# Plain fp32 products in the second attention of a two-layer kernel, and scatters from a ring of staged rows

## The chip, the cores and the metric

The kernel runs on one core of a Trainium2 chip, in one launch. The metric is the time of an execution on the device in microseconds; the median over runs is compared.

## What is computed

Two layers are applied to `x`, 8 sequences of 256 tokens, 256 wide, all in fp32. In each layer `x = x + s * g`: `s` is an attention of the layer-normed `x`, and `g` the SiLU of a mixture of experts of the same `x`. The change lies in the second layer's attention (16 heads, 128 wide, 64 slots per head) and in what feeds its mixture of experts (16 experts, 4 per token):

```python
q = rope((hs @ Wq.T).reshape(B, T, H, DK)); k = rope((hs @ Wk.T).reshape(B, T, H, DK))
v = (hs @ Wv.T).reshape(B, T, H, DV)
s = clip(hs @ Ws1.T @ Ws2.T + bs2, -CLAMP, CLAMP)
z = cumlogsumexp(s, axis=2); es = exp(s); enz = exp(-z)
A = where(mask, einsum('bhtd,bhjd->bhtj', q, k) * scale, 0.0)
qv = softmax(enz * einsum('bhtj,bhjm->bhtm', A, es), axis=-1)
W2 = where(mask, einsum('bhtm,bhjm->bhtj', qv * enz, es), 0.0)
o = einsum('bhtj,bhjd->bhtd', W2, v)
o_n = o * rsqrt(mean(o * o) + EPS) * g_norm_weight
s_out = (o_n * silu(hs @ Wg.T)) @ Wo.T
```

## The kernel before

The kernel is written out engine by engine. TensorE (PE) does products and transposes, VectorE (DVE) and ScalarE (ACT) read its results out of PSUM, GpSimd (POOL) does elementwise work in SBUF and issues indirect DMAs, SyncE (SP) issues the other DMAs. Each engine works through its own list in order; semaphore counts tie the lists together.

The first layer comes first: its attention in four turns, then its experts block by block, then a stage that combines expert outputs and shared expert, token tile by token tile. Then the second attention runs, sequence by sequence (`t` from 0 to 7), and within a sequence over 8 pairs of heads (`pp`). It is software-pipelined: in the step of pair `pp`, the engines prepare the next pair ("ahead": QK and VG products, slot scores, running sum), work on this one ("now") and finish the one before ("behind": gating, transposing, projecting). The step crosses sequences, so the first QK of sequence `t + 1` is in the last steps of `t`. Sequence 0 and sequence 7 are written out; sequences 1 to 6 are a loop on PE, ACT and DVE. POOL's and SP's lists are written out in full. The second mixture of experts follows.

**Split products.** The heavy products (`queries_keys`, called QK here; `values_gates`, VG; `project`; `running_sum`) take fp32r operands. Each operand is split into an upper part (the value cast to fp32r) and a lower part (value minus upper), and a product is the sum of three: upper by upper, upper by lower, lower by upper (`TERMS`). ACT makes the upper parts (`upper_qk`, `upper_vg`, `upper_wo`, one more copy in `exp_scores`, one of the transposed outputs); POOL and DVE make the lower parts: POOL `lower_qk` (L1661) for both heads, `lower_vg` (L1665) for the even head and `lower_es` (L1673), DVE `lower_vg` (L1542) for the odd head, `lower_og` (L1547), `lower_wo` (L1553), and `lower_x` once per sequence. The weights are split again for every sequence.

**Order of a pair on PE** (`pair`): scores of the pair (L1309), slot scores of the next pair, QK of the next even head (L1269), slots_read (L1295 to L1297), VG of that head (L1282), transposes of the gated outputs (L1344), running sum (L1252, L1255), QK of the next odd head, projection of the pair before (L1355), transposes of qe (L1325), half of VG of the odd head, slots_write (L1290), the other half, mix_values. QK has one bank of PSUM, so each QK waits until DVE has rotated the one before (`rot_s_ready`, L1526).

**Order of a pair on DVE**: two masked copies (L1538), clipping (L1594), `lower_wo`, gating (`gated`, L1580, after POOL's RMS step L1680 to L1685), softmax over slots (L1602, L1606, L1609), rotation of the even head (L1526), `lower_og`, gates, `lower_vg`, rotation of the odd head, a sum, two masked copies, a reciprocal (L1630), gates; in some steps norm work of the next sequence and, in sequence 0, the routing of the experts.

**Scatters.** The normed rows go to the experts' input `xg1` by indirect DMAs from POOL, 64 in all: 128 rows for one of four choices. They read `norm1.xn`, the buffer of the sequence's normed rows. In sequences 1 to 7, pairs 1 to 4, two are issued per pair. The rows of sequence 0 are normed again at the end of sequence 7, and scattered there, eight in pairs 6 and 7. DVE waits for a sequence's scatters before it overwrites `norm1.xn`. SP stores the normed rows to DRAM (`xn1`) as well.

Of the kernel before, what the change touches and what calls it, by code (L numbers as in the profile page):

```python
# [73 lines left out]
RINGX, RINGY = 4, 3  # L74
# [27 lines left out]
def build(nc, A, out, phases=3):  # L102
    with ExitStack() as ctx:
# [28 lines left out]
        tri_r, ones_r = sb("tri_r", [P, P], F32R), sb("ones_r", [P, P], F32R)  # L132
# [10 lines left out]
        SPLIT1 = 2 * (KC * SEQ + 2 * 2 * KC * DK + 2 * D + 2 * SEQ + SEQ)  # L143
        with nc.sbuf_tensor("split", [P, SPLIT1], F32R) as split:
            pass
# [4 lines left out]
        used = {"attention": 0, "blocks": 0, "stay": 0, "slots": SPLIT1, "experts": 0, "route1": S_AT}  # L150
# [26 lines left out]

        def part(at, *shape):
            n = int(np.prod(shape))
            names = "abcd"[:len(shape)]  # L180
            return split[:, at:at + n].rearrange(f"p ({' '.join(names)}) -> p {' '.join(names)}",
                                                 **dict(zip(names, shape)))


        x1_split = part(0, 2, KC, SEQ)
        w_qk = part(2 * KC * SEQ, 2, 2 * KC * DK)
        w_vg = part(2 * KC * SEQ + 4 * KC * DK, 2, 2 * KC * DK)
        at1 = 2 * KC * SEQ + 8 * KC * DK
        w_out = part(at1, 2, 2, D)
        og_split = part(at1 + 4 * D, 2, 2, SEQ)  # L190
        es_split = part(at1 + 4 * D + 4 * SEQ, 2, SEQ)
        TERMS = ((0, 0), (0, 1), (1, 0))

# [81 lines left out]
        BLOCKS_AT = SPLIT1 + 2 * 512 + 32  # L277
        used["blocks"] = BLOCKS_AT
        NORM0_WORDS = KC * CH + CT * 10
        assert BLOCKS_AT > 2 * KC * CH + HPQ * KC * CH  # L280
# [38 lines left out]
        class Route:  # L319
# [147 lines left out]
            def pool_scatter(self, pool, rows, c, k, src):  # L467

                pool.indirect_dma_start(out=rows, out_offset=bass.IndirectOffsetOnAxis(ap=self.index[:, k, c:c + 1], axis=0),  # L469
                                        in_=src, in_offset=None).then_inc(self.scattered.sem, 16)  # L470
# [476 lines left out]
        def act_blocks0(act):  # L947
# [55 lines left out]
            act_slots(act, 0, "before")  # L1003
# [6 lines left out]
        def dve_blocks0(dve):  # L1010
# [94 lines left out]
            dve_slots(dve, 0, None, "before")  # L1105
# [68 lines left out]
        qeT = carve("slots", SEQ)  # L1174
        okmax, oksum, rs, ssq, ms, rstd1, comb = (carve("slots", ST, 2) for _ in range(7))
        og = carve("slots", 2, ST, DK)
        assert used["slots"] <= S_AT - 256
# [5 lines left out]
        xn1_stored = sem("xn1_stored")  # L1183
        squares = og
# [5 lines left out]
        og_turned, out1_done = count("og_turned", PAIR1), count("out1_done", 1)  # L1190
# [11 lines left out]
        es_lower = count("es_lower", PAIR1)  # L1202
        rot_c_ready, qk_ready, qe_ready = count("rot_c_ready", NH1), count("qk_ready", NH1), count("qe_ready", PAIR1)
        x1_upper, x1_lower = count("x1_upper", 1), count("x1_lower", 1)
        qk_upper, qk_lower, vg_upper, vg_lower = (count(n, NH1) for n in ("qk_upper", "qk_lower", "vg_upper", "vg_lower"))
        og_upper, wo_upper, wo_lower = count("og_upper", PAIR1), count("wo_upper", PAIR1), count("wo_lower", PAIR1)
# [13 lines left out]
        def steps(pp, part):  # L1220

            stays = part != "last"
            return stays or pp < LAST - 1, stays or pp < LAST, pp >= 0 and (stays or pp <= LAST), pp >= 1
# [5 lines left out]
        def pe_slots(pe, t, part, beside=False):  # L1229
# [19 lines left out]
            def running_sum(pp):  # L1249
                pe.wait_ge(es_lower.sem, es_lower.at(t, pp + 1))  # L1250
                for n in range(2):
                    pe.matmul(ps[:, 0, SEQ:2 * SEQ], tri_r[:, :], es_split[:, n, :], start=n == 0, stop=False,  # L1252
                              skip_group_check=True)
                for n in range(2):
                    last = pe.matmul(ps[:, 0, SEQ + P:2 * SEQ], ones_r[:, :], es_split[:, n, 0:P], start=False, stop=n == 1,  # L1255
                                     skip_group_check=True)
                last.then_inc(cum_done.sem, 1)

            def queries_keys(h):
                if h % NH1 == 0:  # L1260
                    pe.wait_ge(x1_lower.sem, x1_lower.at(t, h // NH1 + 1))
                pe.wait_ge(qk_lower.sem, qk_lower.at(t, h + 1))
                if h:
                    pe.wait_ge(rot_s_ready.sem, rot_s_ready.at(t, h))
                for which in range(2):
                    for n, (wp, xp) in enumerate(TERMS):
                        for kc in range(KC):
                            at = (which * KC + kc) * P
                            last = pe.matmul(ps[:, 2, which * SEQ:(which + 1) * SEQ], w_qk[:, wp, at:at + P],  # L1269
                                             x1_split[:, xp, kc, :], start=n == 0 and kc == 0,  # L1270
                                             stop=n == len(TERMS) - 1 and kc == KC - 1)
                last.then_inc(qk_done.sem, 1)

            def values_gates(h, tiles=range(ST)):
                if 0 in tiles:
                    pe.wait_ge(vg_lower.sem, vg_lower.at(t, h + 1))
                    if h:
                        pe.wait_ge(gate_ready.sem, gate_ready.at(t, h))
                for c in tiles:
                    for n, (wp, xp) in enumerate(TERMS):  # L1280
                        for kc in range(KC):
                            last = pe.matmul(ps[:, 3, c * 2 * DK:(c + 1) * 2 * DK], x1_split[:, xp, kc, c * P:(c + 1) * P],  # L1282
                                             w_vg[:, wp, kc * 2 * DK:(kc + 1) * 2 * DK], start=n == 0 and kc == 0,
                                             stop=n == len(TERMS) - 1 and kc == KC - 1)
                if ST - 1 in tiles:
                    last.then_inc(vg_done.sem, 1)
# [60 lines left out]
            def project(pp):  # L1347
                pe.wait_ge(wo_lower.sem, wo_lower.at(t, pp + 1))
                pe.wait_ge(ogT_ready.sem, ogT_ready.at(t, pp + 1))
                for hh in range(2):  # L1350
                    h = 2 * pp + hh
                    for c in range(ST):
                        for n, (wp, gp) in enumerate(TERMS):

                            last = pe.matmul(ps[:, 7, c * D:(c + 1) * D], og_split[:, gp, hh, c * P:(c + 1) * P],  # L1355
                                             w_out[:, wp, hh, :], start=h == 0 and c == 0 and n == 0,
                                             stop=h == NH1 - 1 and n == len(TERMS) - 1, skip_group_check=True)
                if pp == PAIR1 - 1:
                    last.then_inc(out1_done.sem, 1)

            def pair(pp):
                _, ahead, now, behind = steps(pp, part)
# [56 lines left out]
        def act_slots(act, t, part, beside=False):  # L1419
            def next_tokens(turn):  # L1420
                if part != "before":
                    norm1.act_all(act, turn)
                act.wait_ge(norm1.xT_ready.sem, norm1.xT_ready.at(turn, KC))
                act.copy(x1_split[:, 0, :, :], norm1.xT).then_inc(x1_upper.sem, 1)

# [7 lines left out]
            def exp_scores(pp):  # L1433
                act.wait_ge(s_clipped.sem, s_clipped.at(t, pp + 1))
                act.activation(es_both[:, pp % 2, :], s_clip, ACT.Exp)
# [883 lines left out]
```

## Time and profile before

| | |
|---|---|
| time, median of 3 runs | 2118.66 us (2117.87 to 2124.27) |
| the profiled execution's own time | 2123.49 us |
| its span, first to last instruction | 2121.7 us |
| PE busy | 1905.0 us, 90% of the span |
| VectorE busy | 1417.6 us, 67% |
| ScalarE busy | 998.2 us, 47% |
| GpSimd busy | 1009.6 us, 48% |
| mean granted clock of TensorE | 0.956 |

Busy times are sums over the whole span, which holds stages with different limits. The granted clock is the share of full speed: 1 is 2.4 GHz, 0.5 is 1.2 GHz. A plain fp32 product stands in the trace as two matmul records, an fp32r product as one. Matmuls overlap, so the time of one in a row of them is read from start to start and not from its own duration.

### The profile page before, as it was taken

The page shows a single profiled execution, that of the slowest core. Times are in us where ns is not written, and L with a number is a line of the kernel's source. Part 1 is how long each engine was busy: PE and PEld are TensorE (multiplying, and loading weights), DVE is VectorE, ACT ScalarE, POOL GpSimd, SP SyncE. Part 2 cuts the span into 40 slices and gives each one's busy share as a digit, 9 for nine tenths or more (in the row PEclk, how much of TensorE's full clock was granted, in tenths as well). Part 3 has the DMA queues.
Part 4 walks back from the last instruction along what each step waited for, and adds up shares of the span by engine and source line. Part 5 has one row for each costly group of instructions (what it writes and reads, how often), then busy time and mean ns, then how long its engine had stood idle before and what let it go on. Part 6 is the DMA issues. An engine that isn't in the chain of part 4 may idle for free.

```text
span 2121.7 us, 38348 instructions
## 1 busy us (share of the span) xinstructions
PE 1905.0 (90%) x13358; PEld 1538.0 (72%) x13358; DVE 1417.6 (67%) x2947; ACT 998.2 (47%) x3170; POOL 1009.6 (48%) x1048
## 2 busy tenths in 40 slices
PE   6999999999996988889898898988998987999986
PEld 4767666756565878888888888888888886666654
DVE  5777777743365897777787777776877775333356
ACT  3656554633332544555455554554555543333322
POOL 2000001310164775777777777777787874000056
PEclk9999999999997998999999999999999998999999
DMA  9500000133411000000000000000000223233334
GB/s 337 185 1 2 1 2 17 52 100 94 154 59 65 1 6 1 11 16 2 16 11 11 16 1 16 11 6 16 6 16 11 77 70 120 92 95 93 93 117 128
DMA packets 73643, 112.88 MB, mean 53 GB/s; under 512 B 9248, under 2 KB 63648, under 8 KB 70784
## 3 DMA queue, kind: packets, MB, share of 16 engines
q1 hardware_dynamic: 64112, 84.28, 11.9%
q0 software_dynamic: 9216, 25.18, 3.7%
q8 instruction: 118, 1.93, 0.4%
q10 hardware_dynamic: 144, 1.05, 0.1%
q14 instruction: 53, 0.43, 0.1%
HBM read 62.77 MB, written 47.71 MB: 52 GB/s over the span
## 4 chain that ended last, share of the span: by engine, by line
PE 56%; DVE 18%; POOL 12%; issue 7%; ACT 4%; DMA 2%; DVEq 0%; POOLq 0%; SPq 0%; ACTq 0%
PE ps L1269 6%; PE ps L1355 5%; PE ps L1282 5%; PE ps L1762 4%; PE ps L607 4%; PE ps L591 3%; PE ps L626 3%; DVE work L1580 3%; POOL xg L469 3%; PE ps L1781 2%; PE ps L870 2%; POOL work L1957 2%; PE ps L1290 2%; POOL work L1682 2%; DVE work L1526 2%
## 5 line engine op out<-in xcount | busy, mean ns | idle before, releaser
L1269 PE MATMUL ps<-split 128*128 128x256 f32 x1536 | 226.9, 301 | 84.6 <-DVE work L1526 71.4
L1269 PEld LDWEIGHTS ps<-split 128*128 128x128 f32 x1536 | 208.0, 205 | 91.9 <-issue 77.5
L1282 PE MATMUL ps<-split 128*128 128x256 f32 x1536 | 238.5, 299 | 0.0
L1282 PEld LDWEIGHTS ps<-split 128*128 128x128 f32 x1536 | 202.4, 196 | 7.7
L1650 POOL TENSOR_TENSOR work<-work,rope 128x512 f32<-128x512 f32 x128 | 183.1, 1430 | 36.0 <-ACT work L1459 35.1
L1957 POOL DMA_INDIRECT work<-yg,work x64 | 62.6, 978 | 257.6 <-DMA yg<-work 237.1
L469 POOL DMA_INDIRECT xg<-work x96 | 95.3, 992 | 171.1 <-PE ps L597 155.9
L1661 POOL TENSOR_TENSOR split<-weights,split 128x512 fp32r<-128x512 f32 x128 | 165.4, 1293 | 10.5 <-ACT split L1442 10.5
L1656 POOL TENSOR_TENSOR work<-work 128x512 f32<-128x512 f32 x128 | 164.6, 1286 | 5.1
L710 ACT ACTIVATE work<-ps,work 128x128 f32<-128x128 f32 x256 | 95.2, 372 | 150.7 <-DVE work L809 148.8
L748 DVE COPY work<-ps 128x384 f32<-128x384 f32 x256 | 129.6, 547 | 8.9 <-PE ps L607 8.8
L1538 DVE TENSOR_TENSOR work<-ps,keep_w 128x384 f32<-128x384 f32 x128 | 65.4, 552 | 91.5 <-PE ps L1291 91.5
L1355 PE MATMUL ps<-split 128*128 128x256 f32 x768 | 120.3, 314 | 3.4 <-DVE split L1547 3.4
L712 ACT ACTIVATE work<-ps,work 128x256 f32<-128x256 f32 x256 | 122.2, 477 | 0.0
L1355 PEld LDWEIGHTS ps<-split 128*128 128x128 f32 x768 | 114.6, 225 | 4.2 <-issue 4.2
L1309 PE MATMUL ps<-work 64*128 64x256 f32 (+1 forms) x1024 | 102.1, 339 | 14.5 <-issue 13.1
L1894 DVE SCALAR_TENSOR_TENSOR work<-work,ps 128x176 f32<-128x176 f32 (+1 forms) x95 | 34.9, 367 | 116.7 <-ACT work L1845 116.7
L1630 DVE RECIPROCAL work<-ps 128x256 f32<-128x256 f32 x64 | 111.8, 1747 | 0.0
L241 POOL TENSOR_TENSOR work<-work,minus_half 128x2 f32<-128x2 f32 (+1 forms) x13 | 2.6, 201 | 229.2 <-DVE work L228 229.1
L1580 DVE SCALAR_TENSOR_TENSOR work<-ps,work 128x128 f32<-128x128 f32 x256 | 71.8, 342 | 59.5 <-POOL work L1685 59.4
L1665 POOL TENSOR_TENSOR split<-weights,split 128x512 fp32r<-128x512 f32 x63 | 81.1, 1287 | 63.2 <-ACT split L1455 63.2
L607 PE MATMUL ps<-ident,work 128*128 128x128 f32 x768 | 107.7, 276 | 3.6 <-DVE work L748 3.6
(235 smaller groups left out, 5047.3 us busy)
## 6 DMA issues: line engine op xcount, KB each, us to landing
work<-xg SPq DMA_DIRECT2D x118, 128.0 KB, 2.2
yg<-work SPq DMA_DIRECT2D x118, 128.0 KB, 1.7
xg<-work SPq DMA_DIRECT2D x6, 2048.0 KB, 17.4
weights<-in_w SPq DMA_DIRECT2D x8, 1024.0 KB, 9.5
weights<-in_f SPq DMA_DIRECT2D x8, 1024.0 KB, 4.9
weights<-in_f SPq DMA_DIRECT2D x1, 4864.0 KB, 17.5
weights<-in_wo SPq DMA_DIRECT2D x1, 2048.0 KB, 8.2
xn<-work SPq DMA_DIRECT2D x8, 256.0 KB, 2.1
```

The lines of the kernel that those rows point to most:

```text
L469: pool.indirect_dma_start(out=rows, out_offset=bass.IndirectOffsetOnAxis(ap=self.index[:, k, c:c + 1], axis=0), in_=src, in_offset=None).t ...
L607: last = pe.transpose(ps[:, 4 + hh, k * P:(k + 1) * P], prob[:, s % RING, hh, k * P:(k + 1) * P], ident[:, :])
L712: act.activation(pr[:, P:BLK], sc[:, 0:SEQ], ACT.Exp, bias=nmax[:, s % RING, 1, hh:hh + 1], accum_out=total[:, bb, 1, h:h + 1]).then_inc(e ...
L748: dve.tensor_copy(probT[:, s % 2, hh, :], ps[:, 4 + hh, 0:BLK]).then_inc(probT_ready.sem, 1)
L1269: last = pe.matmul(ps[:, 2, which * SEQ:(which + 1) * SEQ], w_qk[:, wp, at:at + P], x1_split[:, xp, kc, :], start=n == 0 and kc == 0, stop ...
L1282: last = pe.matmul(ps[:, 3, c * 2 * DK:(c + 1) * 2 * DK], x1_split[:, xp, kc, c * P:(c + 1) * P], w_vg[:, wp, kc * 2 * DK:(kc + 1) * 2 * D ...
L1355: last = pe.matmul(ps[:, 7, c * D:(c + 1) * D], og_split[:, gp, hh, c * P:(c + 1) * P], w_out[:, wp, hh, :], start=h == 0 and c == 0 and n ...
L1580: last = dve.scalar_tensor_tensor(og[:, hh, c, :], ps[:, 6, at:at + P], comb[:, c, hh:hh + 1], gate[:, (2 * pp + hh) % 4, c, :], ALU.mult, ...
L1630: dve.reciprocal(enz[:, n % 2, :, :].rearrange("p c n -> p (c n)"), ps[:, 0, SEQ:2 * SEQ])\
L1650: pool.tensor_tensor(qk[:, h % 4, :, :], raw[:, h % 2, :, :], rope[:, 0, :].unsqueeze(1).broadcast_to([P, 2, SEQ]), ALU.mult).then_inc(rot ...
L1656: pool.tensor_tensor(qk[:, h % 4, :, :], qk[:, h % 4, :, :], rot_s[:, h % 2, :, :], ALU.add)\
L1661: pool.tensor_tensor(w_qk[:, 1, :], w1(h, 0, 2 * KC * DK), w_qk[:, 0, :], ALU.subtract).then_inc(qk_lower.sem, 1)
```

## The change

1. The four split products become plain fp32 products on the operands themselves. `TERMS`, the tiles of split parts and every operation that made upper and lower parts of the QK, VG and projection operands and of `es` go. The factor `g_half`, which was applied to the projection weights, is applied in ACT's copy of the transposed outputs.
2. The scatters read a ring `xs` of four tiles of 128 rows. SP waits for its store of a sequence's normed rows in `xn1` and loads the two tiles back into the ring, each as soon as the tile four before it has been scattered. POOL issues the 64 scatters spread evenly over the 56 pairs of sequences 1 to 7, one per pair and two in every seventh. The rows of sequence 0 are not normed again; DVE no longer waits for scatters.
3. The waits of SP ahead of the expert weights, which overwrite the attention's weights, are now on the products themselves (`vg_done`, `out1_done`).

```diff
             def running_sum(pp):
-                pe.wait_ge(es_lower.sem, es_lower.at(t, pp + 1))
-                for n in range(2):
-                    pe.matmul(ps[:, 0, SEQ:2 * SEQ], tri_r[:, :], es_split[:, n, :], start=n == 0, stop=False,
-                              skip_group_check=True)
...
+                pe.wait_ge(es_ready.sem, es_ready.at(t, pp + 1))
+                pe.matmul(ps[:, 0, SEQ:2 * SEQ], keep_w[:, 0:P], es_both[:, pp % 2, 0:SEQ], start=True, stop=False,
+                          skip_group_check=True)
+                pe.matmul(ps[:, 0, SEQ + P:2 * SEQ], keep_w[:, P:2 * P], es_both[:, pp % 2, 0:P], start=False, stop=True,
+                          skip_group_check=True).then_inc(cum_done.sem, 1)
 
             def queries_keys(h):
                 if h % NH1 == 0:
-                    pe.wait_ge(x1_lower.sem, x1_lower.at(t, h // NH1 + 1))
-                pe.wait_ge(qk_lower.sem, qk_lower.at(t, h + 1))
+                    pe.wait_ge(norm1.xT_ready.sem, norm1.xT_ready.at(t, KC * (h // NH1 + 1)))
+                if h % 2 == 0:
+                    pe.wait_ge(w1_loaded[h // 2 % PAIR1], 16)
                 if h:
                     pe.wait_ge(rot_s_ready.sem, rot_s_ready.at(t, h))
                 for which in range(2):
-                    for n, (wp, xp) in enumerate(TERMS):
-                        for kc in range(KC):
-                            at = (which * KC + kc) * P
-                            last = pe.matmul(ps[:, 2, which * SEQ:(which + 1) * SEQ], w_qk[:, wp, at:at + P],
-                                             x1_split[:, xp, kc, :], start=n == 0 and kc == 0,
-                                             stop=n == len(TERMS) - 1 and kc == KC - 1)
+                    for kc in range(KC):
+                        last = pe.matmul(ps[:, 2, which * SEQ:(which + 1) * SEQ], w1(h, (which * KC + kc) * P, P),
+                                         xT[:, kc, :], start=kc == 0, stop=kc == KC - 1)
                 last.then_inc(qk_done.sem, 1)
...
-            def lower_qk(h):
-                pool.wait_ge(qk_upper.sem, qk_upper.at(t, h + 1))
-                pool.tensor_tensor(w_qk[:, 1, :], w1(h, 0, 2 * KC * DK), w_qk[:, 0, :], ALU.subtract).then_inc(qk_lower.sem, 1)
...
                 if behind:
-                    lower_wo(pp - 1)
                     gated(pp - 1)
...
-                    act.copy(og_split[:, 0, :, :].rearrange("p a b -> p (a b)"), ps[:, 1, :]).then_inc(og_upper.sem, 1)
+                    act.activation(ogT.rearrange("p a b -> p (a b)"), ps[:, 1, :], ACT.Copy, scale=g_half[:, 0:1])\
+                       .then_inc(ogT_ready.sem, 1)
...
                 sp.dma_start(xn1[t * SEQ:(t + 1) * SEQ, :].rearrange("(c p) d -> p c d", p=P), norm1.xn).then_inc(xn1_stored, 16)
+                sp.wait_ge(xn1_stored, 16 * (t + 1))
+                for c in range(ST * t, ST * t + ST):
+                    if c >= RINGS:
+                        sp.wait_ge(xs_scattered[c % RINGS], 16 * K1 * (c // RINGS))
+                    sp.dma_start(xs[:, c % RINGS, :], xn1[c * P:(c + 1) * P, :]).then_inc(xs_loaded[c % RINGS], 16)
...
-                    if t:
-                        scatter_rows(ST * t, pp, (1, 2, 3, 4))
...
+                    at, pairs = (t - 1) * PAIR1 + pp - 1, SEQ_END * PAIR1
+                    for n in range(at * TILES * K1 // pairs, (at + 1) * TILES * K1 // pairs):
+                        c, k = n // K1, n % K1
+                        if k == 0:
+                            pool.wait_ge(xs_loaded[c % RINGS], 16 * (c // RINGS + 1))
+                        route1.pool_scatter(pool, xg1[:, :], c, k, xs[:, c % RINGS, :], xs_scattered[c % RINGS])
```

`values_gates` and `project` change as `queries_keys` does: four products where twelve were.

## Rows read from the trace of the kernel before

**Rows 1.** The page: the span, and part 1, busy us of an engine.
```profile
span 2121.7 us, 38348 instructions
PE 1905.0 (90%) x13358; PEld 1538.0 (72%) x13358; DVE 1417.6 (67%) x2947; ACT 998.2 (47%) x3170; POOL 1009.6 (48%) x1048
```

**Rows 2.** Busy us by stretch: PE, PEld, DVE, ACT, POOL, clock, DMA share, GB/s.
```profile
656.00:686.00 30.00, 13.18 (x66) 11.91 (x65) 14.30 (x33) 8.79 (x21) 9.28 (x16) 0.65 0.24 84
686.00:863.00 177.00, 153.74 (x1186) 144.90 (x1187) 147.00 (x293) 85.05 (x233) 123.21 (x119) 0.91 0.01 3
863.00:1762.00 899.00, 803.38 (x6466) 754.93 (x6465) 677.94 (x1281) 474.89 (x1316) 698.34 (x707) 0.96 0.06 19
1762.00:1798.00 36.00, 23.68 (x144) 20.99 (x144) 15.53 (x33) 9.60 (x31) 17.70 (x21) 0.72 0.33 117
```

**Rows 3.** Groups by line, 863 to 1762: count, busy us, mean ns, idle before.
```profile
L1269 PE MATMUL ps<-split 128*128 128x256 f32 x1272 | 187.4, 300 | 64.8 <-DVE work L1526 64.8
...
L1661 POOL TENSOR_TENSOR split<-weights,split 128x512 fp32r<-128x512 f32 x106 | 137.0, 1293 | 6.5 <-ACT split L1442 6.5
...
L1542 DVE TENSOR_TENSOR split<-weights,split 128x512 fp32r<-128x512 f32 x53 | 69.2, 1306 | 2.6
L1665 POOL TENSOR_TENSOR split<-weights,split 128x512 fp32r<-128x512 f32 x53 | 68.2, 1287 | 57.7 <-ACT split L1455 57.7
...
L1553 DVE SCALAR_TENSOR_TENSOR split<-weights,g_half,split 128x512 fp32r<-128x512 f32 x53 | 39.7, 750 | 0.0
...
L1547 DVE TENSOR_TENSOR split<-ps,split 128x512 fp32r<-128x512 f32 x53 | 36.6, 691 | 19.0 <-ACT split L1498 19.0
```

**Rows 4.** Waits, 863 to 1762: who for whom, total us, times, longest.
```profile
DVE work L1580 <- POOL work L1685: 52.5, 34, 2.5
...
PE ps L1344 <- DVE work L1580: 15.8, 28, 1.3
...
PE ps L1309 <- issue: 13.1, 5, 2.9
```

**Rows 5.** PE in order of time, one pair: start, us, instructions, wait before.
```profile
1250.88 1.67 PE L1269 MATMUL ps<-split 128*128 128x256 f32 x12 [0.44 <-DVE work L1526]
1252.39 1.60 PE L1355 MATMUL ps<-split 128*128 128x256 f32 x12
1253.83 0.38 PE L1325 MATMUL ps<-ident,work 128*128 128x128 f32 x2
...
1260.56 1.58 PE L1309 MATMUL ps<-work 64*128 64x256 f32 x16 [2.52 <-issue]
...
1265.21 1.67 PE L1282 MATMUL ps<-split 128*128 128x256 f32 x12
...
1267.08 0.48 PE L1252 MATMUL ps<-split,tri_r 128*128 128x256 f32 x2
...
1268.16 1.67 PE L1269 MATMUL ps<-split 128*128 128x256 f32 x12 [0.43 <-DVE work L1526]
```

**Rows 6.** PE in order of time: plain fp32 products of the first attention.
```profile
352.74 1.89 PE L528 MATMUL ps<-weights,work 128*128 128x256 f32 x8
354.56 0.70 PE L591 MATMUL ps<-work 32*128 32x256 f32 x4
```

**Rows 7.** DVE in order of time: the pair of rows 5, and the last pair.
```profile
1265.44 0.49 DVE L1602 TENSOR_TENSOR work<-ps,work 128x128 f32<-128x128 f32 x2
...
1266.41 0.99 DVE L1609 TENSOR_TENSOR work<-work 128x256 f32<-128x256 f32 x1
1267.33 0.68 DVE L1526 TENSOR_TENSOR work<-ps,rope 128x512 f32<-128x512 f32 x1
...
1776.34 0.42 DVE L1609 TENSOR_TENSOR work<-work 128x256 f32<-128x256 f32 x1
```

**Rows 8.** POOL in order of time, in the pair of rows 5.
```profile
1265.82 1.31 POOL L1661 TENSOR_TENSOR split<-weights,split 128x512 fp32r<-128x512 f32 x1 [0.26 <-ACT split L1442]
```

**Rows 9.** PE in order of time: the first QK of the second attention.
```profile
668.43 2.90 PE L1269 MATMUL ps<-split 128*128 128x256 f32 x12 [11.62 <-POOL split L1661]
```

More of the change, by code:

```diff
@@ L149, in build @@
         room = {"attention": S_AT, "blocks": S_AT, "stay": S_AT, "slots": S_AT, "experts": S_AT, "route1": LEFT}
-        used = {"attention": 0, "blocks": 0, "stay": 0, "slots": SPLIT1, "experts": 0, "route1": S_AT}
+        used = {"attention": 0, "blocks": 0, "stay": 0, "slots": 0, "experts": 0, "route1": S_AT}
         def carve(loop, *shape, parts=P, dt=F32):
@@ L1183, in build @@
         xn1_stored = sem("xn1_stored")
+        xs_loaded = [sem(f"xs_loaded{n}") for n in range(RINGS)]
+        xs_scattered = [sem(f"xs_scattered{n}") for n in range(RINGS)]
         squares = og
@@ L1352, in project @@
                     for c in range(ST):
[L1353 to L1359, printed above, removed]
+                        last = pe.matmul(ps[:, 7, c * D:(c + 1) * D], ogT[:, hh, c * P:(c + 1) * P],
+                                         weights[:, W1O + h * D:W1O + (h + 1) * D], start=h == 0 and c == 0,
+                                         stop=h == NH1 - 1, skip_group_check=True)
+                last.then_inc(out1_done.sem, 1)
             def pair(pp):
-                _, ahead, now, behind = steps(pp, part)
+                ahead, now, behind = steps(pp, part)
                 if pp == LAST and ahead:
@@ L1467, in gates @@
                 act.activation(gate[:, h % 4, :, :], vg[:, :, 1, :], ACT.Tanh, scale=0.5).then_inc(gate_tanh.sem, 1)
-            if part == "before":
-                next_tokens(0)
-                upper_qk(0)
-                return
             for pp in (-1, 0) if part == "first" else range(1, PAIR1 + 1):
-                further, ahead, now, behind = steps(pp, part)
+                ahead, now, behind = steps(pp, part)
                 if pp == LAST and ahead:
@@ L1584, in dve_slots @@
             for pp in (-1, 0) if part == "first" else range(1, PAIR1 + 1):
-                further, ahead, now, behind = steps(pp, part)
+                ahead, now, behind = steps(pp, part)
                 n = pp + 1
@@ L1631, in dve_slots @@
                        .then_inc(enz_ready.sem, 1)
-                if part != "first":
+                if part == "middle":
                     if pp == LAST - 3:
@@ L1636, in dve_slots @@
                         dve.wait_ge(xn1_stored, 16 * (t + 1))
-                        if beside is None:
-                            dve.wait_ge(route1.scattered.sem, route1.scattered.at(0, 16 * ST * K1 * t))
                         norm1.dve_scale(dve, t + 1, x_next)
-                    if pp == LAST - 1 and part != "last":
-                        lower_x(t + 1)
                 if ahead:
@@ L1688, in pool_slots @@
             for pp in (-1, 0) if part == "first" else range(1, PAIR1 + 1):
-                further, ahead, now, behind = steps(pp, part)
-                if pp == LAST - 2:
+                ahead, now, behind = steps(pp, part)
+                if pp == LAST - 2 and part == "middle":
                     norm1.pool_all(pool, t + 1)
@@ L2059, in _ @@
             sp.wait_ge(xn1_stored, 16 * BATCH)
-            sp.wait_ge(route1.scattered.sem, route1.scattered.at(0, route1.at_all()))
+            for n in range(RINGS):
+                sp.wait_ge(xs_scattered[n], 16 * K1 * TILES // RINGS)
             for n in range(RINGX):
```

163 lines of the change are left out of this document (27 added, 136 removed).

## The prediction

> **What bounds the kernel now.** I read the head of the page first, then sums by stretch, the waits, and single pairs in order of time. On the page TensorE (PE) is busy for 90% of the span [rows 1]. That figure can mislead, because a stretch may be full of work and still hold waits, or run at the lower clock. So the second view cuts the span: the second attention lies between 656 and 1798 us, and its steady part is 863 to 1762 us, 899 us long [rows 2]. There PE is busy 803 us, DVE 678, POOL 698, ACT 475, and the mean granted clock is 0.96.
>
> One line counts the pairs: a pair issues 24 matmuls at L1269, and 1272 stand in that stretch, so 53 pairs, 16.96 us each [rows 3]. The waits say where PE loses time. It waits 64.8 us ahead of L1269 for DVE's rotation at L1526 [rows 3], 15.8 us ahead of L1344 for the gated outputs of L1580, and 13.1 us on "issue", five times, once for each loop turn [rows 4].
>
> A pair at full clock shows the work alone. From one odd QK at 1250.88 to the next at 1268.16 are 17.28 us, of which 2.52 are issue and 0.43 the rotation [rows 5]; 14.33 us remain. The last products of a row before a wait also run out unoverlapped: L1252 to L1269 takes 1.08 us, 0.65 without the wait, of which I put 0.17 down to this run-out. So the bare work is 14.16 us, and 53 pairs make 750. The lower clock (0.96 granted is 8% of the time at half rate, or 4% lost) costs about 36 us. 750 + 13 + 81 of waits + 36 = 880 of 899; the other 19 us are the run-outs (79 waits by 0.17: 13) and the six changes of sequence. PE is the bound, but some 130 of 899 us are waits, run-outs and lost clock.
>
> **Price of the plain products.** Per pair, twelve-pass groups go five times: both QKs, the two VGs (one split in halves), and the projection. A group of twelve fp32r passes takes 1.51 us (1250.88 to 1252.39) or 1.44 (to 1253.83) [rows 5]. The replacement is four plain fp32 products, and this kernel already runs them in the same shape: L528, 128x256 with all 128 rows, leaves two records per product, and eight records take 1.82 us to the start of the next line [rows 6]. So each group costs PE 0.31 us more, not less: 1.55 us per pair. At least it is 0.22 (from first start to last end, 1.89 against 1.67), at most 0.38 (1.82 against 1.44): 24 us less or 19 more over 53 pairs. The running sum has two passes of 256 and two of 128 columns instead of the same count of cheap ones; by 1.82 / 8 = 0.23 and half of that they take 0.65 rather than 0.48, 0.17 more. PE's work rises from 14.16 to 15.88 us a pair. Left to itself this edit loses 53 x 1.72 = 91 us in the steady part.
>
> **What the removed splitting gives back.** DVE loses, per pair, 1.31 us at L1542, 0.69 at L1547 and 0.75 at L1553; POOL loses two of 1.29 at L1661, one of 1.29 at L1665 and the small subtraction at L1673 [rows 3]; ACT loses the matching upper halves. DVE and POOL thus shed 2.75 and about 4.6 of their 12.8 and 13.2 us of work a pair. This counts only as far as it shortens PE's waits, so the chain matters: slots_read ends, DVE does L1602, L1606, L1609, then rotates at L1526, and only then can odd QK start. In the fast pair slots_read ends at 1265.21 [rows 5], L1602 starts at 1265.44, L1609 takes 0.99 from 1266.41 and the rotation 0.68 from 1267.33 [rows 7]. POOL holds L1661 from 1265.82 to 1267.13 just then [rows 8]. At 1776.34, where POOL has nothing of this kind, L1609 takes 0.42 [rows 7]. L1661 is removed, and POOL's rotation of even QK should be over by then, so I take 0.42, with 0.99 as the other bound.
>
> The Trainium skill, page SBUF — State Buffer, section "SBUF: two separate sides", says that a DVE operation with two SBUF inputs and a GpSimd operation shut each other out for a whole instruction. The trace agrees (0.99 against 0.42); by that page the lower bound is the one to take wherever POOL is idle.
>
> New balance of that pair: the rotation ends 0.57 earlier through L1609 and about 0.27 later because even QK pushes slots_read back by 0.31. It would release PE at 1268.16 - 0.30 = 1267.86. PE without the wait would be there at 1267.73 - 0.17 + 2 x 0.31 + 0.17 = 1268.35. The wait is gone, with 0.5 us to spare; with L1609 still at 0.99 a wait of 0.1 us remains. In the slower pairs DVE's gating waited 52.5 us for POOL's L1685 [rows 4]. POOL's list has L1665 ahead of that step, and two scatters in half of the pairs; now it has one scatter in most pairs and none of the subtractions, so L1344's 15.8 us should go too. The lost clock follows PE's waits of nearly 2 us; with PE full I take it as regained, and bound it by nothing regained.
>
> Steady part after: 53 x 15.88 = 842, + 13 issue, + 6 for changes of sequence = 861, that is 38 less. If the 19 us are no run-outs, 874, 25 less. I take 33, as some waits of 0.1 us will remain.
>
> **The ring and the moved scatters.** 64 scatters stay 64. POOL is left with 13.2 - 4.6 = 8.6 us of work in a 15.9 us pair, about 1.1 scatters of a microsecond included, so they hide in its own slack. SP gains 16 loads of 128 KB, a wait for each store, and a wait for the ring's freed rows. Behind that SP wait stand the next store, which DVE's scaling needs one sequence later, and at the end the expert weights. A tile's row group is freed in the sequence before it is loaded, so I cost all this at nothing; if the cover failed, POOL's next RMS step and with it L1344 would be late. DVE's wait for the scatters goes; the last sequence loses its extra normalization. The last two scatters now go in the closing pair, behind its RMS step, and the experts' first loads wait for them; beside them run the last gating and projection, and what they may outlast these by is within the bounds of the closing stretch below.
>
> **The edges.** At the start the first QK stands behind POOL's L1661: PE waits 11.62 us ahead of L1269 at 668.43 [rows 9]. That wait goes, but the logits behind it need x rows that DVE and POOL finish as late as that; between 0 and 11.6 I take 5. In the first sequence (686 to 863, 177 us) DVE is busy 147 us with the routing [rows 2], and removed work of 2.75 a pair meets PE's increase; between 0 and 15 I take 5. In the closing 36 us the clock is 0.72 and each step waits for the one before: two subtractions of 0.69 leave the chain, the projections at half clock get longer, scatters no longer delay the RMS step. Between a loss of 2 and a gain of 4 I take 1.5. Expert weights now wait for the products instead of the splits, later by a few us, under 20 us of the closing pairs.
>
> **Sum.** 33 + 5 + 5 + 1.5 = 44.5 us less. The profiled execution took 2123.5 (span 2121.7) and would take 2079; it lies 4.8 above the median, so against the median of 2118.66 I forecast **2074 us**, its own range 2056 to 2090.
>
> **Rivals.**
> 1. *The first sequence and the edges give all they can*: 6 more in the steady part, 10 in the first sequence, 6 at the start: 2052. Against it: the routing's DVE work stays.
> 2. *A wait stays in each pair.* If odd QK still waits 0.43 and its run-out 0.17, as in the fast pair, 53 x 0.6 = 32: 2106. For it: the spare is only 0.5 us.
> 3. *The clock does not recover*: 36 us come back, 2110. For it: the 2.52 us issue gaps stay, and half-rate passes are longer. Against it: the fast pair, which has that gap, runs at full rate. The Trainium skill, page TensorE: Matmul & The Clock Gate, section "What's actually happening", says that throttled is the default and activity releases it; by that page a fuller PE speaks against this rival. The trace agrees where it shows it: the group at 668.43, behind a wait of 11.62 us, lasts 2.90 us [rows 9], the one at 1268.16 1.67 [rows 5].
> 4. *Slower*: PE's waits are not shortened, because something other than DVE's removed work sets the rotation: ACT's copy of even QK, or the RMS step. Then 81 + 13 us of waits and run-outs stay on top of the longer products: 2168, and 2204 with the lost clock. It decides once about 0.7 us of waiting is left per pair (44.5 us over some 63 pairs). Against it: in the fast pair every link of the chain is a DVE operation running back to back.
>
> That the change does not do what it says gets no chance: the products and the moved scatters both stand in the code.
>
> **Chances.** Forecast 0.61, rival 1 0.09, rival 2 0.11, rival 3 0.06 (a third of it within 0.3%), rival 4 0.09, a mixture of 2 and 3 that ends near no change 0.04. So faster 0.85, same 0.06, slower 0.09. 0.3% (about 6 us) is what a measurement here can tell from no change. Up to 2108 the range takes in the forecast and rival 2; down to 2054 it leaves out most of rival 1.
>
> **What would show it.** In the steady part: a pair of 15.9 us; 16 records of 215 to 230 ns each at the QK line instead of 24; PE busy well above 0.95 of the stretch with a clock of 0.99 or 1; no wait of PE for the rotation beyond 5 us in total; L1609's successor near 0.45; POOL busy below 0.7 of the stretch. The first QK should start near 657. Wrong would be records longer than 230 ns at full clock, a wait at the rotation of more than 0.5 us a pair, or POOL waiting for the staged rows.

## The result, and the profile after

The changed kernel takes 2057.68 us (median of 8 runs, 2052.97 to 2059.66), the kernel before 2118.85 beside it: ratio 0.9702, 95% interval 0.9686 to 0.9718. 44.5 us less were forecast, 61 were found: the time lies 1.7 us inside the lower edge of the forecast's own range (2056 to 2090). The profiled execution has a span of 2055.5 us, 66 less than [rows 1].

The page of the kernel after; the queue's columns are packets, MB, share.

```profile
span 2055.5 us, 34692 instructions
PE 1955.0 (95%) x12078; PEld 1513.7 (74%) x12078; DVE 1206.7 (59%) x2739; ACT 820.3 (40%) x2777; POOL 701.8 (34%) x790
...
q8 instruction: 69, 1.13, 0.2%
```

Busy time by stretch of the kernel after, columns and cuts as in [rows 2]:

```profile
656.00:674.00 18.00, 6.69 (x33) 6.16 (x31) 7.93 (x23) 3.56 (x10) 4.05 (x9) 0.65 0.30 112
674.00:841.00 167.00, 155.87 (x915) 133.44 (x916) 109.75 (x247) 53.93 (x162) 68.13 (x73) 0.93 0.01 4
841.00:1698.00 857.00, 855.54 (x5483) 746.78 (x5482) 512.01 (x1127) 334.19 (x1005) 454.38 (x502) 1.00 0.06 22
1698.00:1736.00 38.00, 28.47 (x147) 22.51 (x146) 12.24 (x30) 9.87 (x33) 13.19 (x17) 0.82 0.31 105
```

In the long stretch PE is busy 855.54 of 857 us at full clock, and from 856 to 1700 the view of PE's waits is empty: the three of [rows 4] and the 64.8 us of [rows 3] are gone. POOL fell from 698 us to 454.

One pair of the kernel after, PE and then DVE in order of time (answers to [rows 5] and [rows 7]):

```profile
1270.40 1.89 PE L1239 MATMUL ps<-work,weights 128*128 128x256 f32 x8
1272.13 1.89 PE L1319 MATMUL ps<-weights,work 128*128 128x256 f32 x8
1273.85 0.38 PE L1290 MATMUL ps<-ident,work 128*128 128x128 f32 x2
...
1283.26 1.95 PE L1248 MATMUL ps<-weights,work 128*128 128x256 f32 x8
...
1286.13 1.03 PE L1239 MATMUL ps<-work,weights 128*128 128x256 f32 x4
```
```profile
1283.46 0.49 DVE L1501 TENSOR_TENSOR work<-ps,work 128x128 f32<-128x128 f32 x2 [0.66 <-PE ps L1262]
...
1284.44 0.42 DVE L1508 TENSOR_TENSOR work<-work 128x256 f32<-128x256 f32 x1
1284.78 0.68 DVE L1452 TENSOR_TENSOR work<-ps,rope 128x512 f32<-128x512 f32 x1
```

From odd QK to odd QK are 15.73 us (15.88 forecast). A group of plain products takes 1.73 us from start to start. The rotation ends at 1285.46, 0.67 us before odd QK needs it. Between corresponding odd QKs, 53 pairs apart, the steady part lasts 844.1 us (856.2 to 1700.3) where it lasted 898.7 (863.5 to 1762.25): 54.6 less, 33 forecast. The first sequence takes 177.7 us in both. The rest of the 66: 7.4 us before the first odd QK, 4.3 after the last.

So far the sum looks right and too small. The experiments show that it was right for a partly wrong reason. In them every ratio is to the kernel before, timed beside that run.

### The profile page after: what moved, and what is told of

The parts are those of the page before. It is cut to its first block, busy times and chain, and to the rows that moved or that the text cites. A ratio compares the mean times of both kernels' runs of the same rounds, so it can differ in the third digit from the quotient of the medians.

```text
span 2055.5 us, 34692 instructions
## 1 busy us (share of the span) xinstructions
PE 1955.0 (95%) x12078; PEld 1513.7 (74%) x12078; DVE 1206.7 (59%) x2739; ACT 820.3 (40%) x2777; POOL 701.8 (34%) x790
## 4 chain that ended last, share of the span: by engine, by line
PE 82%; DVE 6%; POOL 4%; DMA 2%; issue 2%; ACT 2%; POOLq 0%; DVEq 0%; SPq 0%; ACTq 0%
PE ps L1248 11%; PE ps L1239 10%; PE ps L1319 6%; PE ps L1632 5%; PE ps L583 4%; PE ps L1274 4%; PE ps L567 3%; PE ps L602 3%; PE ps L1262 3%; PE ps L1261 3%; PE ps L1260 3%; PE ps L1651 2%; PE ps L846 2%; PE ps L1255 2%; POOL work L1827 2%
## 5 line engine op out<-in xcount | busy, mean ns | idle before, releaser
L1248 PE MATMUL ps<-weights,work 128*128 128x256 f32 x1024 | 268.6, 396 | 0.0
L1239 PE MATMUL ps<-work,weights 128*128 128x256 f32 x1024 | 244.3, 382 | 0.0
L1248 PEld LDWEIGHTS ps<-weights,work 128*128 128x128 f32 x1024 | 183.5, 194 | 25.6
L1239 PEld LDWEIGHTS ps<-work,weights 128*128 128x128 f32 x1024 | 186.5, 192 | 21.5 <-DVE work L1452 0.8
L686 ACT ACTIVATE work<-ps,work 128x128 f32<-128x128 f32 x256 | 95.2, 372 | 150.7 <-DVE work L785 149.9
L1452 DVE TENSOR_TENSOR work<-ps,rope 128x512 f32<-128x512 f32 x128 | 87.9, 686 | 85.7 <-ACT work L1396 85.7
L1319 PE MATMUL ps<-weights,work 128*128 128x256 f32 x512 | 124.7, 388 | 2.0 <-ACT work L1429 2.0
L1319 PEld LDWEIGHTS ps<-weights,work 128*128 128x128 f32 x512 | 99.3, 194 | 16.7 <-ACT work L1429 2.8
L1401 ACT COPY work<-ps 128x256 f32<-128x256 f32 x128 | 47.1, 368 | 154.7 <-PE ps L1248 154.7
L1632 PE MATMUL ps<-weights,work 128*128 x316 | 106.8, 460 | 0.5 <-ACT work L1709 0.5
L1418 ACT ACTIVATE work<-ps,work 128x128 f32<-128x128 f32 x256 | 90.4, 365 | 42.0 <-PE ps L1262 41.8
L1459 DVE SCALAR_TENSOR_TENSOR work<-work,ps 128x256 f32<-128x256 f32 x128 | 50.6, 395 | 95.4 <-ACT work L1404 95.3
L1260 PE MATMUL ps<-work 128*128 128x64 f32 (+1 forms) x512 | 96.9, 271 | 9.0 <-DVE work L1464 9.0
```

The lines of the kernel that those rows point to most:

```text
L1239: last = pe.matmul(ps[:, 2, which * SEQ:(which + 1) * SEQ], w1(h, (which * KC + kc) * P, P), xT[:, kc, :], start=kc == 0, stop=kc == KC - 1)
L1248: last = pe.matmul(ps[:, 3, c * 2 * DK:(c + 1) * 2 * DK], xT[:, kc, c * P:(c + 1) * P], w1(h, 2 * KC * DK + kc * 2 * DK, 2 * DK), start=kc ...
L1260: pe.matmul(outs[0], left[:, 0:P], rhs[0], start=True, stop=True)
L1319: last = pe.matmul(ps[:, 7, c * D:(c + 1) * D], ogT[:, hh, c * P:(c + 1) * P], weights[:, W1O + h * D:W1O + (h + 1) * D], start=h == 0 and ...
L1632: last = pe.matmul(ps[:, 2 + b % 2, 0:GUW], xb4T[:, b % 2, kc * P:(kc + 1) * P], experts1[:, bass.ds(offset[b] + kc * GUW, GUW)], start=kc ...
```

## Experiments

The pairs are compared in one table. Each entry is the time from one odd QK to the next (read from the start times at the QK line) in the fifth of the eight sequences. The columns are named by the pair of the loop in which the interval ends; "8/1" holds the return of the loop over the sequences, "7" the transposes of the next sequence's normed rows. The kernel before issues two scatters at the end of each of pairs 1 to 4, ahead of the RMS step of pairs 2 to 5.

```
pair            8     8/1      2      3      4      5      6      7
before      14.69   17.27  16.69  18.19  18.19  17.61  17.51  16.40
after       15.74   15.73  15.73  15.73  15.74  15.73  15.74  17.42
ring only   14.69   17.31  14.69  14.69  14.70  17.62  16.59  16.41
plain only  15.74   15.73  15.73  15.73  15.74  15.73  15.73  17.43
split kept  15.73   19.85  17.50  17.56  17.55  18.50  15.94  17.50
short prod. 14.28   21.45  14.25  14.25  14.25  14.27  14.28  16.28
longer code 15.73   18.64  15.73  15.74  15.73  15.74  15.73  17.42
bunched     14.68   17.27  16.69  17.94  18.18  18.99  16.59  16.40
POOL reliev.14.55   19.15  14.55  14.55  14.55  15.63  14.55  17.32
DVE reliev. 15.28   20.30  17.28  18.56  18.95  19.50  17.25  16.83
```

### Each half alone

The ring alone (products split as before):

```diff
-                    if t:
-                        scatter_rows(ST * t, pp, (1, 2, 3, 4))
+                    at, pairs = (t - 1) * PAIR1 + pp - 1, SEQ_END * PAIR1
+                    for n in range(at * TILES * K1 // pairs, (at + 1) * TILES * K1 // pairs):
...
+                        route1.pool_scatter(pool, xg1[:, :], c, k, xs[:, c % RINGS, :], ...)
```

> Only the second half of the change: the scatters read the ring of staged rows, one per pair over seven sequences, and the last sequence no longer normalises sequence 0 again; the products stay split into fp32r passes with all their splitting work and waits. My theory (the gain comes from the splitting work and its waits): nothing that can be measured, 2119 us, between 2112 and 2125, and the pairs keep their length. Rival (the ring itself is worth a good part, by taking the scatters' bursts and their hold on the norm's rows out of two sequences): 2098 to 2110.

The plain products alone are the changed kernel with the old `scatter_rows` from `norm1.xn`.

> Only the first half of the change: plain fp32 products and no splitting work; the scatters read the norm's own rows in the old places. My theory: all of the gain, 2058 us, between 2054 and 2064. Rival (the ring is worth a good part): 2068 to 2080, and in the sequences that scatter the pairs are longer than 15.73 us.

Measured: the ring alone 2055.19 us, ratio 0.9697 (0.968 to 0.9713); the plain products alone 2056.12, ratio 0.9699 (0.9673 to 0.9724). Each half gives as much as both together. For the ring the theory failed outright. That the two give the same number is chance. The ring leaves PE 41.5 us of waits for the rotation and 13.4 us on issue, and its steady part (841.6 us) runs at a mean clock of 0.98, where the kernel before has 0.96. The plain products remove the gaps, the lost clock and all but 0.9 us of the waits of that part, and pay for it: 1.65 us a pair by the runs below (1.48 for five groups, 0.17 for the running sum), 87 us over 53 pairs. What the two have in common shows on POOL. First a slow pair of the kernel before, then a pair of the ring alone, both in order of time:

```profile
1293.44 1.29 POOL L1665 TENSOR_TENSOR split<-weights,split 128x512 fp32r<-128x512 f32 x1 [2.30 <-ACT split L1455]
1294.88 1.05 POOL L469 DMA_INDIRECT xg<-work  x1 [0.16 <-issue]
1296.24 0.97 POOL L469 DMA_INDIRECT xg<-work  x1 [0.30 <-issue]
1297.23 0.21 POOL L1680 TENSOR_TENSOR work<-work,minus_half 128x4 f32<-128x4 f32 x1
...
1298.64 0.20 POOL L1685 TENSOR_TENSOR work<-work 128x4 f32<-128x4 f32 x1
...
1300.72 1.28 POOL L1650 TENSOR_TENSOR work<-work,rope 128x512 f32<-128x512 f32 x1
```
```profile
1261.59 1.29 POOL L1667 TENSOR_TENSOR split<-weights,split 128x512 fp32r<-128x512 f32 x1 [0.44 <-ACT split L1459]
1263.05 1.05 POOL L469 DMA_INDIRECT xg<-work  x1 [0.17 <-issue]
1264.14 0.22 POOL L1682 TENSOR_TENSOR work<-work,minus_half 128x4 f32<-128x4 f32 x1
...
1265.55 0.20 POOL L1687 TENSOR_TENSOR work<-work 128x4 f32<-128x4 f32 x1
```

In the slow pair two scatters stand on POOL ahead of the RMS step (L1680 to L1685), in the ring's pair one: from the start of the subtraction (L1665, L1667 in the ring's run) to the RMS step are 3.79 us and 2.55. POOL is not full in the slow pair. It is busy 13.72 of 18.19 us there, and waits 2.30 us for ACT's L1455; in the ring's pair it is busy 13.42 of 14.69. The slow pair goes on, on DVE and PE of the kernel before:

```profile
1298.88 1.13 DVE L1580 SCALAR_TENSOR_TENSOR work<-ps,work 128x128 f32<-128x128 f32 x4 [1.55 <-POOL work L1685]
...
1300.89 1.40 DVE L1609 TENSOR_TENSOR work<-work 128x256 f32<-128x256 f32 x1
1302.21 0.68 DVE L1526 TENSOR_TENSOR work<-ps,rope 128x512 f32<-128x512 f32 x1
```
```profile
1303.04 2.61 PE L1269 MATMUL ps<-split 128*128 128x256 f32 x12 [1.91 <-DVE work L1526]
1305.44 2.19 PE L1355 MATMUL ps<-split 128*128 128x256 f32 x12
```

The late RMS step makes the gating late by 1.55 us, and with it all that DVE does before the rotation. PE waits 1.91 us and then runs the next groups in 2.61 and 2.19 us instead of 1.6, because the granted clock falls after the wait. Busy times and clock (the 0.50) right after it, columns as in [rows 2]:

```profile
1303.50:1306.50 3.00, 3.00 (x16) 3.00 (x15) 1.99 (x4) 1.59 (x4) 1.44 (x3) 0.50 0.00 0
```

What POOL waits for at 1293.44 closes a circle. PE, and then ACT, at the start of the same pair:

```profile
1284.85 1.71 PE L1269 MATMUL ps<-split 128*128 128x256 f32 x12 [1.90 <-DVE work L1526]
...
1291.18 0.98 PE L1282 MATMUL ps<-split 128*128 128x256 f32 x6
```
```profile
1292.19 0.37 ACT L1464 COPY work<-ps 128x256 f32<-128x256 f32 x1 [1.62 <-PE ps L1282]
...
1292.74 0.62 ACT L1455 CAST split<-weights 128x512 fp32r<-128x512 f32 x1
```

Odd QK and what follows on PE up to the second half of VG take 7.31 us, ACT's copies with the next even head's upper part 1.17, POOL from L1665 through both scatters to the end of the RMS step 5.40, DVE from the gating to the rotation 4.01, the four handoffs 0.30: together 18.19 us, the length of the pair (1284.85 to 1303.04). Each step waits for the one before, so whatever stands in this circle lengthens the pair, and an operation beside it does not. The runs that follow fit this reading, but none moved a scatter or a subtraction within POOL's list to test it by itself.

### Is it the spreading?

The ring as above, but `if pp > 4: return` and `at = (t - 1) * 4 + pp - 1` over `SEQ_END * 4` pairs.

> The ring alone, products split, but the scatters from the ring bunched as in the kernel before: in pairs 1 to 4 of each of the seven sequences, two or three a pair, none in the others. Theory (new, after the ring alone took as much off as the whole change): what the ring does is to spread the scatters; GpSimd's list, about 14 us of work in a pair of 14.7, holds one scatter and not two. Then the bunched ring is as slow as the kernel before: 2118 us, between 2105 and 2135. Rival (VectorE's wait for the scatters and the second normalization of sequence 0, which the ring also removes, are what counted): 2052 to 2062.

Measured: 2133.07 us, ratio 1.005 (1.0029 to 1.007), and the pairs are close to those of the kernel before. PE's waits, 860 to 1770, of the bunched ring and then of the ring alone:

```profile
PE ps L1273 <- DVE work L1530: 64.7, 52, 1.9
PE ps L1348 <- DVE work L1584: 25.1, 28, 2.5
PE ps L1313 <- issue: 13.1, 5, 2.9
```
```profile
PE ps L1273 <- DVE work L1530: 41.5, 51, 1.9
PE ps L1313 <- issue: 13.4, 5, 2.8
PE ps L1348 <- DVE work L1584: 9.8, 13, 4.5
```

So the wait of DVE for the scatters and the second normalization, which this run leaves out too, are worth nothing that shows. The spreading is the ring's whole effect, as far as these runs can tell.

### Whose splitting work?

POOL relieved: the kernel before with the running sum and the even head's VG plain (`lower_es` and POOL's `lower_vg` fall away).

> The kernel before, scatters and all, with only two of its products a pair made plain: the running sum and the values and gates of the even head. That takes 2.0 us a pair of subtractions off GpSimd (0.74 and 1.29) and puts 0.5 us on TensorE; VectorE keeps all three of its subtractions. Theory (GpSimd's overfull list in the scatter pairs is the cause): the scatter pairs fall to 15 to 16 us and the kernel to 2065 us, between 2045 and 2085. Rival (VectorE's subtractions held the rotation, as the prediction had it): 2110 to 2135.

DVE relieved: the kernel before with the odd head's VG and the projection plain (`lower_vg`, `lower_og` and `lower_wo` on DVE fall away).

> The kernel before, scatters bunched as they were, with the projection and the values and gates of the odd head plain: all three of VectorE's subtractions go (2.75 us a pair, and ScalarE's three copies for them), GpSimd keeps every one of its own, TensorE gets 0.62 us a pair more. Theory (GpSimd's list in the scatter pairs is what makes the waits): the scatter pairs stay near 17 to 18 us, 2115 us, between 2095 and 2140. Rival (VectorE's share of the splitting held the rotation, as much as GpSimd's): 2075 or less, the pairs near 15 us.

Measured: POOL relieved 2037.25 us, ratio 0.9598 (0.9571 to 0.9624); DVE relieved 2143.89, ratio 1.0127 (1.0102 to 1.0152). The first is better than the theory's range, the second 4 us above it; neither rival came. Waits of PE, 860 to 1770, POOL relieved and then DVE relieved:

```profile
PE ps L1311 <- issue: 14.3, 5, 3.0
PE ps L1267 <- DVE work L1522: 9.8, 13, 0.8
PE ps L1346 <- DVE work L1575: 6.7, 2, 4.5
```
```profile
PE ps L1271 <- DVE work L1528: 64.6, 51, 1.9
PE ps L1350 <- DVE work L1582: 15.7, 28, 1.3
PE ps L1315 <- issue: 12.9, 5, 2.8
```

Without its three subtractions a pair DVE leaves PE's waits as they were (64.6 and 15.7 us, against 64.8 and 15.8 in [rows 3, 4]), and the longer products come on top (15.28 against 14.69 us in pair "8"). POOL two microseconds a pair lighter takes most of both away, with the scatters still bunched. One of the two subtractions, L1665, stood in the circle; DVE's three stand beside it.

### The price, and what it hides

> The kernel before with the products alone changed to plain fp32 on the whole operands; every instruction that splits an operand still runs and every wait of TensorE for it stays, but nothing reads the split parts; the transposed gated rows are copied whole in place of their upper part. This has the price of the plain passes (1.7 us a pair) and none of what the change removes. My theory: slower than before, because the rotation's loop itself holds a QK product that is 0.3 us longer; with 54 pairs in the steady part at least 0.6 us each and at most 1.7 us: 2150 to 2205, with 2170 the likeliest. Rival (the waits for the rotation, 1.5 us a pair, take the longer passes up): 2113 to 2130. A third (the plain passes themselves are worth something, since they keep TensorE's clock up): under 2110.

The edit: plain `matmul`s on `w1(h, ...)` and `norm1.xT` in the kernel before, all splitting kept. Measured 2154.5 us, ratio 1.015 (1.0131 to 1.0168): slower by 34, within the theory's bounds and below its likeliest. PE's waits for DVE shrink to 44.3 us ahead of QK and 4.0 ahead of the transposes, so part of the longer passes falls into waiting time.

> The changed kernel with its five groups of plain products a pair put back to as many fp32r passes as before had, on two constant tiles, so without any splitting work (the products' values are left out; the waits are those of the changed kernel). TensorE's own work in a pair falls by 1.55 us. My theory (TensorE alone sets the pair of 15.73 us, the other engines' chain has 0.7 us to spare): the pair falls by about 0.7 us to 15.0, and then TensorE waits again for the rotation; 2020 us, between 2005 and 2035. If TensorE stays the bound the whole way, 54 x 1.55 = 84 us less, about 1972. Rival (the chain of VectorE and ScalarE sets the pair already): 2050 to 2060. On the 13 us of gaps at the loop's return that the change took away: if they are hidden only while TensorE never waits, they come back here (one pair in eight 2.5 us longer); if what removed them is the shorter program or the ring, they stay away.

```diff
-                    for kc in range(KC):
-                        last = pe.matmul(ps[:, 2, which * SEQ:(which + 1) * SEQ], w1(h, (which * KC + kc) * P, P),
-                                         xT[:, kc, :], start=kc == 0, stop=kc == KC - 1)
+                    for n in range(3 * KC):
+                        last = pe.matmul(ps[:, 2, which * SEQ:(which + 1) * SEQ], flat_w[:, :], flat_x[:, :],
+                                         start=n == 0, stop=n == 3 * KC - 1)
```

Measured 2009.05 us, ratio 0.9466 (0.9441 to 0.9492). The time lies in the theory's range, the mechanism does not hold. The pair is 14.25 us, not 15.0: in these pairs PE still waits for no engine, so the others have at least 1.5 us a pair to spare, twice the 0.67 read off the changed pair. Five groups cost 15.73 - 14.25 = 1.48 us more as plain products, 0.30 each (0.31 forecast). But "8/1" is 21.45, with PE's waits on issue, 860 to 1770:

```profile
PE ps L1275 <- issue: 19.7, 9, 3.1
```

### The gaps at the loop's return

The profile of the kernel before has 118 packets (of 16 KB each) on the queue "instruction", the one after 69. With the plain products and the waits kept they are 114, with the short products 123; with the plain products alone 69. The start times of these packets show about nine a turn of the loop in the kernel before, two of them 3 us apart at its start, and in the changed kernel none from 954 to 1616 us, that is from the end of the loop's first turn to the end of its last. The edit puts five `pe.wait_ge(w1_loaded[n], 16)` ahead of `slots_read(pp)` in the changed kernel:

> The changed kernel with five more waits a pair on TensorE, all for loads that were over long before, so 40 more instructions in a turn of the loop and nothing more to do. Theory: the 2.5 us gaps went because TensorE's program for one turn of the loop became short enough not to be fetched again (the instruction queue moved 69 packets of 16 KB with plain products and no split waits, 115 with plain products and the split waits, 118 before); then the packets come back to 110 to 125, five or six gaps of 2.5 to 3 us come back with them, and the time is 2071 us, between 2064 and 2078. Rival (the gaps are hidden because TensorE never runs dry): 2055 to 2061, whatever the packets do.

Measured 2071.47 us, ratio 0.9758 (0.9726 to 0.9789). The page's queue and PE's waits, 860 to 1770, of this run:

```profile
q8 instruction: 114, 1.87, 0.4%
```
```profile
PE ps L1274 <- issue: 12.8, 5, 2.8
```

40 satisfied waits a turn (23 more semaphore instructions in the trace) cost 12 us by the two ratios, 14 by the two medians. The gaps are fetches of TensorE's own program, and they went because the turn became short enough (816 matmul records and 26 semaphore instructions a turn where there were 976 and 57); the rival, a PE that never runs dry, falls here and with the short products.

### Better than both

The ring with a plain running sum, the cheapest relief of POOL, and then with the even head's VG too:

> The ring, with the products split as before except the running sum, which is plain: 0.74 us a pair less on GpSimd, 0.17 more on TensorE. A candidate better than both. Theory (GpSimd's list sets the pairs of the ring alone): the pairs of 16 to 18 us that the ring alone still has fall towards 14.7, and the kernel to 2030 us, between 2015 and 2045. Rival (the rotation's chain on VectorE sets them): 2050 to 2060.

> The ring together with the two plain products that relieved GpSimd (running sum, values and gates of the even head); the rest split. A candidate better than all so far. Theory: with GpSimd relieved TensorE already sets most pairs at 14.55 us, so spreading the scatters has little left to give: 2033 us, between 2022 and 2042, against 2037 for the same two products without the ring. Rival (the two remedies add up): below 2015.

Measured 2053.93 us (ratio 0.9655, 0.9622 to 0.9688), outside the theory's range and in the rival's, and not clearly better than the ring alone: pairs of 14.46 and of 15.6 us stand side by side, and PE still waits 33.9 us for the rotation. The circle above is one reading of why 0.74 us less on POOL does not help: this subtraction (L1673) comes behind the RMS step, at 1298.80 in the slow pair, and so beside the circle. No run tested that. With the even VG 2029.11 us, ratio 0.9562 (0.9541 to 0.9584), the best of all: pairs of 14.55 us nearly throughout, each turn with its gap (13.5 us on issue in all). Its interval overlaps that of POOL relieved (2037), so that the ring adds anything there is likely but not shown.

## Why the prediction was right in its total and wrong in some of its steps

- **Price of plain products**: 15.88 us of work a pair forecast, 15.73 found; 0.31 a group, 0.30 found. Right. (By the prediction's own 0.23 us a record the running sum comes to 0.68, not 0.65; it took 0.65.)
- **The waits go** (81 us): right, none is left. The cause was half right. The prediction saw that POOL's L1665 and the two scatters made the gating late, but put only the 15.8 us ahead of L1344 down to it. The 64.8 us ahead of L1269 it put on DVE's chain, L1609 and the removed subtractions. This step failed: with DVE's subtractions gone and POOL as it was, that wait stays at 64.6 us, and with POOL relieved it falls to 9.8. L1609 did fall, to 0.42.
- **The ring costs nothing and gives nothing**: the step that failed as a statement on the ring. By itself it gives as much as the whole change (0.9697). Its term in the sum was right only because the plain products had relieved POOL already: 2056.12 without the ring, 2057.68 with it.
- **The issue gaps stay** (13 us): the mis-sized term. They went, with TensorE's shorter program.
- **The lost clock returns** (36 us): right, 0.96 to 1.00 in the steady part.
- **Steady part**: 53 x 15.73 = 834, and six changes of sequence at 1.69 (17.42 - 15.73) are 10: 844, as measured. Against the 861 worked out, the pair gives 8 and the gaps 13, and the changes of sequence take 4; the prediction then cut 38 to 33 for waits of 0.1 us that did not remain.
- **First sequence**: 5 forecast, 0 found. With the short products it lasts 169.5 us (680.7 to 850.2), so the price of the plain ones seems to take up what the removed splitting gave. How much of these 8 us is the price is not shown: with the longer code, whose products are those of the changed kernel, the stretch takes 172.3 us, at a granted clock of 0.98 against 0.94.
- **Start**: 5 forecast, 7.4 found at the first odd QK. QK itself starts at 653.94 without a wait, and as foreseen PE then waits for the logits' rows, 8.24 us:

```profile
653.94 1.89 PE L1239 MATMUL ps<-work,weights 128*128 128x256 f32 x8
...
664.66 0.66 PE L829 MATMUL ps<-ident,work 128*128 128x128 f32 x2 [8.24 <-DVE work L1048]
...
678.44 1.89 PE L1239 MATMUL ps<-work,weights 128*128 128x256 f32 x8
```

  But the first odd QK stood at 677.0 (POOL relieved), 678.4 (DVE relieved), 685.8 and 687.1 us (the last two kernels), and all four keep the split ahead of the first QK. So those 7 us can't be put down to the change.
- **Closing stretch**: 1.5 forecast, at most 4; 4.3 found behind the last odd QK. That part takes 359.4 us before and 355.3 after, but 355.6 with the ring bunched and 355.9 with DVE relieved, neither of them faster than the kernel before. So these 4 us can't be put down to the change either.
- **Rivals**: rival 4 named the RMS step as what might set the rotation, and the runs bear that out; its time (2168) did not come, since the change takes L1665 and a scatter from ahead of that step. Rival 1's time (2052) is nearer to the 2057.68 found than the forecast's 2074, but by luck: it looked for the gain at the edges, and what can be put down to the change lies in the steady part.

## What to carry to other kernels

Run each half of a change alone before telling why it works: here both halves take work off the same engine ahead of the same step, each alone gives 64 to 65 us, and together they give no more. How busy an engine is does not tell whether it holds up the others: POOL idles in the slow pairs, and it is what stands on its list ahead of a step that others wait for that counts. So look at its list in a slow repeat and a fast one beside each other, and follow the waits round to where they began. Then buy only the relief that is needed: two of the six groups of products made plain and the scatters spread give 2029 us, where all of the change gives 2058.

## What the runs showed of the hardware

- TensorE's program for one turn of a loop is moved again, in packets of 16 KB, once it is long enough: none after the first turn with 816 matmul records and 26 semaphore instructions a turn, about nine packets a turn with 40 more waits. It costs 2.5 to 3 us a turn on "issue" and some 7 us of a pair where PE is otherwise full (21.45 against 14.25, the lower clock after the gap included). The Trainium skill, page Advanced Engine Details and Errata, section "ISA Cache", says that TensorE's ISA cache holds 128 KB and that a line has 16 KB; eight lines is an estimate from these two figures. The trace agrees: with nine packets a turn (before, split kept, longer code) or ten (short products) all are moved again each turn, and the shorter turn moves none.
- TensorE's granted clock goes with its waits in this kernel: in the steady part it is 0.96 before, where PE waits 65 us for the rotation and 16 for the gating, 0.98 with the ring alone, and 1.00 after, where it does not wait. From 1303.5 to 1306.5, after the wait of 1.91 us, it is 0.50, the lower of its two levels (1.2 GHz).
- The same DVE operation (128x256, both inputs in SBUF) took 0.42 us after, with POOL idle, and 1.40 in the slow pair of the kernel before (from 1300.89), with POOL's L1650 beside it from 1300.72 to 1302.00. This is what the Trainium skill, page SBUF — State Buffer, section "SBUF: two separate sides", leads one to expect: it says that such a pair of operations shut each other out.
